# DVE splits the heads' outputs and ScalarE copies the high parts of the weights in the output projections of a two-batch attention and FFN layer

### Which function is being tuned?

```python
q = rms_norm(h @ Wq + bq, gq); k = rms_norm(h @ Wk + bk, gk); v = h @ Wv + bv
attn = softmax(einsum('bhqd,bhkd->bhqk', q, k) * 128 ** -0.5)
out = einsum('bhqk,bhkd->bhqd', attn, v)          # (2, 512, 32 * 128)
x = layernorm(h + out @ Wo + bo)
gate, up = x @ (Gw + Gb Ga).T, x @ (Uw + Ub Ua).T
y = layernorm(x + (silu(gate) * up) @ (Dw + Db Da).T)
```

### What does the change do?

The low part of each output of the heads from the fifth on is made by DVE, just ahead of the low parts of its weights; it was made by GpSimd. The high parts of the weights from the second four of heads on are copied by ScalarE, after each pair of outputs; DVE copied them. GpSimd keeps the low parts of heads 1 to 3, which now count on a semaphore of their own, and the additions of the bias to the residual.

```diff
 # GpSimd
-                def oT_low(hh, m, early):
+                def oT_low(hh):
                     pool.wait_ge(oT_hi_ready, h0 + hh + 1)
-                    hi, lo = oT_buffers(m, early)
-                    nc.gpsimd.tensor_tensor(lo, qs[:, hh, :], f(hi), ALU.subtract).then_inc(oT_ready, 1)
+                    hi, lo = oT_buffers(hh, True)
+                    nc.gpsimd.tensor_tensor(lo, qs[:, hh, :], f(hi), ALU.subtract).then_inc(oT_early, 1)
...
-                for m in range(4):
-                    oT_low(4 + m, m, False)
                 pool.wait_ge(res_in, 32 * (b + 1))
                 for c in range(TC):
-                    for m in range(4):
-                        oT_low(4 * (c + 2) + m, m, False)
                     nc.gpsimd.tensor_tensor(slots[:, c, :], slots[:, c, :], bo_rows[:, :], ALU.add)\
                         .then_inc(res_ready, 1)
-                with pool.Fori(TC + 2, PAIRS // 2) as p:
-                    for m in range(4):
-                        oT_low(4 * p + m, m, False)
 # ScalarE
+                def wo_high(p, i):
+                    use = (use0, use1)[i](b, "merge") + p
+                    act.wait_ge(w_in[i], 16 * (use + 1))
+                    for part in range(2):
+                        dst = qk_hi[0][:, part, :] if i else flat(w_hi[0], part)
+                        nc.scalar.activation(dst, flat(w_stage[i], part), ACT.Copy).then_inc(w_hi_ready[i], 1)
+
                 def oT_high_four(p):
                     for m in range(4):
                         act.wait_ge(oT_used, (HEADS - 1) * b + 4 * p + m - 3)
                         oT_high(4 * p + m, m)
+                        if m % 2:
+                            wo_high(p, m // 2)
 # DVE
                 def split_wo(p, slabs=(0, 1)):
                     for i in slabs:
-                        dve.wait_ge(oT_used, (HEADS - 1) * b + 4 * p - 2 + 2 * i)
-                        split_slab(i, (use0, use1)[i](b, "merge") + p, *((qk_hi[0], qk_lo[0]) if i else ()))
+                        for m in range(2 * i, 2 * i + 2):
+                            hh = 4 * p + m
+                            dve.wait_ge(oT_hi_ready, h0 + hh + 1)
+                            hi, lo = oT_buffers(m, False)
+                            nc.vector.tensor_tensor(lo, qs[:, hh, :] if isinstance(hh, int) else
+                                                    qs[:, bass.ds(hh, 1), :].rearrange("p a n -> p (a n)"),
+                                                    f(hi), ALU.subtract).then_inc(oT_ready, 1)
+                        for part in range(2):
+                            w_low(i, (use0, use1)[i](b, "merge") + p, part, *((qk_hi[0], qk_lo[0]) if i else ()))
 # TensorE, at the head's first chunk
-                            pe.wait_ge(oT_ready, (HEADS - 1) * b + hh)
+                            pe.wait_ge(*((oT_early, 3 * b + m) if early else (oT_ready, (HEADS - 4) * b + hh - 3)))
```

More of the change, by code:

```diff
@@ L187, in layer_kernel @@
         oT_first = sem("oT_first")
+        oT_early = sem("oT_early")
         oT_ready = sem("oT_ready")
@@ L469, in _ @@
                         wv_low(use0(b, "merge"), c)
-                oT_low(1, 1, True)
+                oT_low(1)
                 pool.wait_ge(p_ready, TC * HEADS * (b + 1))
@@ L476, in _ @@
                     pool.memset(lb_f[:, :, :], 0.0).then_inc(lora_zero, 1)
-                oT_low(2, 2, True)
-                oT_low(3, 3, True)
-                for m in range(4):
-                    oT_low(4 + m, m, False)
+                oT_low(2)
+                oT_low(3)
                 pool.wait_ge(res_in, 32 * (b + 1))
                 for c in range(TC):
-                    for m in range(4):
-                        oT_low(4 * (c + 2) + m, m, False)
                     nc.gpsimd.tensor_tensor(slots[:, c, :], slots[:, c, :], bo_rows[:, :], ALU.add)\
                         .then_inc(res_ready, 1)
-                with pool.Fori(TC + 2, PAIRS // 2) as p:
-                    for m in range(4):
-                        oT_low(4 * p + m, m, False)
                 for c in range(TC):
```

### What does the profiler show before the change?

One profiled execution on the slowest core, in us unless ns is written; L12 is line 12 of the kernel. 1 busy time (PEld: TensorE's weight loads), 2 busy tenths in 40 slices (PEclk: granted clock), 3 DMA queues, 4 the chain that ended last, 5 costly groups with the idle time before them and its releaser, 6 DMA issues.

```text
span 1395.6 us, 24523 instructions
## 1 busy us (share of the span) xinstructions
PE 1380.7 (99%) x7339; PEld 1176.4 (84%) x7339; DVE 979.8 (70%) x2198; ACT 785.0 (56%) x1479; POOL 566.7 (41%) x639
## 2 busy tenths in 40 slices
PE   8999999999999999999999999999999999999998
PEld 7888888888888888888888888888888877888886
DVE  5555578888888886685555888888888787554324
ACT  4444467777777762234444677777777623333322
POOL 4555553233333327645555532333233466222212
PEclk9999999999999999999999999999999999999999
DMA  4333310110011023333333100110110253411002
GB/s 138 90 99 96 91 45 15 30 30 27 18 30 30 15 81 139 105 121 92 103 90 104 33 16 29 30 30 15 30 30 21 88 152 110 147 43 58 12 1 91
DMA packets 74479, 88.15 MB, mean 63 GB/s; under 512 B 4976, under 2 KB 59968, under 8 KB 74448
## 3 DMA queue, kind: packets, MB, share of 16 engines
q1 hardware_dynamic: 73808, 85.66, 20.0%
q0 software_dynamic: 640, 2.10, 0.4%
HBM read 83.55 MB, written 4.19 MB: 63 GB/s over the span
## 4 chain that ended last, share of the span: by engine, by line
PE 93%; DVE 3%; issue 1%; DMA 1%; POOL 0%; SPq 0%; ACT 0%; DVEq 0%; ACTq 0%; POOLq 0%
PE bank L1083 24%; PE bank L1085 23%; PE bank L1084 23%; PE bank L1195 8%; PE bank L1175 4%; PE bank L1171 4%; PE bank L1170 4%; DMA w_stage<-wo 1%; DVE w_lo L758 0%; DVE qk_lo L758 0%; PE bank L1105 0%; DVE qk_hi L753 0%; DVE gu_lo L809 0%; DMA slots<-xT 0%; DVE pT_lo L912 0%
## 5 line engine op out<-in xcount | busy, mean ns | idle before, releaser
L570 ACT ACTIVATE slots<-slots,neg_max,rq 128x512 f32<-128x512 f32 x256 | 208.5, 815 | 102.5 <-POOL neg_max L432 100.0
L417 POOL TENSOR_TENSOR slots<-slots 128x512 f32<-128x512 f32 x128 | 184.4, 1441 | 156.3 <-ACT slots L549 155.7
L912 DVE TENSOR_TENSOR pT_lo<-bank,pT_hi 128x512 fp32r<-128x512 f32 x256 | 176.3, 689 | 91.7 <-ACT pT_hi L576 91.7
L753 DVE CAST w_hi<-w_stage 128x512 fp32r<-128x512 f32 x224 | 100.2, 477 | 159.8 <-PE bank L1085 152.3
L1083 PE MATMUL bank<-xT_hi,w_hi 128*128 128x512 f32 x508 | 198.8, 391 | 0.5 <-DVE w_lo L758 0.5
L1084 PE MATMUL bank<-xT_lo,w_hi 128*128 128x512 f32 x508 | 197.8, 389 | 0.0
L1085 PE MATMUL bank<-xT_hi,w_lo 128*128 128x512 f32 x508 | 197.6, 389 | 0.0
L758 DVE TENSOR_TENSOR w_lo<-w_stage,w_hi 128x512 fp32r<-128x512 f32 x160 | 176.3, 1143 | 0.0
L894 DVE CUSTOM_DVE_ANT_0 slots<-bank,rk_rows 128x512 f32<-128x512 f32 x256 | 175.5, 687 | 0.5 <-issue 0.5
L576 ACT ACTIVATE pT_hi<-bank 128x512 fp32r<-128x512 f32 x256 | 145.0, 593 | 51.8 <-PE bank L1195 50.6
L425 POOL TENSOR_TENSOR qk_lo<-ks,qk_hi 128x512 fp32r<-128x512 f32 x64 | 84.2, 1316 | 166.6 <-ACT qk_hi L564 166.6
(11 more groups left out here) (162 smaller groups left out, 3092.5 us busy)
## 6 DMA issues: line engine op xcount, KB each, us to landing
w_stage<-wk SPq DMA_DIRECT2D x32, 512.0 KB, 3.8
w_stage<-wq SPq DMA_DIRECT2D x32, 512.0 KB, 3.8
w_stage<-wv SPq DMA_DIRECT2D x32, 512.0 KB, 3.8
w_stage<-wo SPq DMA_DIRECT2D x32, 512.0 KB, 3.4
gu_stage<-gate_w SPq DMA_DIRECT2D x5, 512.0 KB, 4.2
gu_stage<-up_w SPq DMA_DIRECT2D x5, 512.0 KB, 5.1
wd<-down_w SPq DMA_DIRECT2D x1, 2560.0 KB, 12.6
slots<-xT SPq DMA_DIRECT2D x2, 1024.0 KB, 6.3
```

The source lines that it names most:

```text
L417: nc.gpsimd.tensor_tensor(acc, acc, slots[:, 6 + u % 2, :], ALU.add).then_inc(sq_added, 1)
L570: nc.scalar.activation(slots[:, s, :], slots[:, s, :], ACT.Exp, bias=neg_max[:, s:s + 1], scale=rq[:, c:c + 1], accum_out=row_sum[:, s:s + ...
L912: nc.vector.tensor_tensor(pT_lo[:, j % 2, :], bank[2 + j % 2][:, :], f(pT_hi[:, j % 2, :]), ALU.subtract).then_inc(pT_ready, 1)
```

### How long did it take before?

| | |
|---|---|
| time, median of 3 runs | 1397.21 us (1396.91 to 1397.61) |
| profiled execution, its own time | 1397.37 us |
| its span | 1395.6 us |
| granted TensorE clock, mean | 0.998 |
| PE busy | 1380.7 us (99%) |
| DVE busy | 979.8 us (70%) |
| ACT (ScalarE) busy | 785.0 us (56%) |
| POOL (GpSimd) busy | 566.7 us (41%) |
| the chain that ended last | PE 93%, DVE 3%, issue 1%, DMA 1% |

### What did the forecast say?

The prediction took TensorE to set the pace in both merges, with four waits for DVE worth 3.6 us as all there was to win. Less 0.9 us of losses gave 2.7, taken as 2.5: 1394.7 us, range 1393.4 to 1397.2.

### What happened to the run time?

New time over old: 0.9978, so close to no change.

The changed kernel takes 1393.63 us (median of 14 runs, 1392.95 to 1396.92), the kernel before 1396.80 us in the same sessions (14 runs): a ratio of 0.9978 with a 95% interval of 0.9970 to 0.9986, so 2.0 to 4.2 us faster, most likely 3.1 us, or 3.2 us between the medians.

What follows compares the result with a forecast made beforehand.

Steps and rivals of the forecast that it cites:

- the 0.2% mark: Bound of 2.8 us on the whole time; chances: faster by over it 0.38, within 0.58, slower by over it 0.04.
- The four waits: Second merge (output projection): TensorE waits for DVE's low parts of weights, costing 0.75, 0.7, 0.7 and 1.5 us, together 3.6.
- A subtraction takes DVE 0.68 us alone: DVE in the merges: up to 1.78 us beside GpSimd's; without those, eight subtractions a four should take 5.5 of 11 us.
- the fourth wait: Second merge, slab wanted at 1171.1 us: DVE ends near 1171.3, as ScalarE's weight copies precede x1's; 0.4 us left.
- a freed slab: Merges: one output copy and two weight copies on ScalarE, then a subtraction, take about 3.2 of 5.5 us.
- the next slab of that kind: Second merge, after the fourth wait's slab: 0.3 us left as loss.
- The first slab of each output projection: Start of each merge: the slab now waits for ScalarE's end of attention, 0.1 us lost at each.
- GpSimd's subtractions leave the output projection: Merges: GpSimd keeps only four additions a batch there, so DVE's subtractions are no longer stretched.
- The sum: Whole kernel: 3.6 less 0.9 is 2.7 us won, taken as 2.5, giving 1394.7 us.
- the 0.9 us allowed for losses: Merges: 0.4 us at the fourth wait, 0.3 at the next slab of that kind, 0.1 at each merge's first slab.
- The strongest way to end slower: Merges: in-order ScalarE blocks on weight loads; each first slab and the x1 copies come over 1 us late: 1400.0 us.

### Why was the prediction right, and which of its terms were not?

The prediction was 1394.7 us, 2.5 us won, in a range of 1393.4 to 1397.2; measured were 1393.63 us, 3.2 us below the 1396.80 of the kernel before. The measured ratio of 0.9978 lies just past the 0.2% mark, for which the prediction gave 0.38, against 0.58 for less; the interval holds both. The main cause is the one it named. In the second batch's output projection TensorE waited four times for DVE's low parts of weights, and DVE was late because GpSimd was subtracting beside it. With GpSimd's subtractions gone, four identical subtractions of DVE (`gu_lo`) fell from 1503 to 685 ns each, and the four waits disappeared. Two pairs of kernels show that it is the neighbour and not the amount of work. When GpSimd made 24 subtractions a batch that nothing read and nothing waited for, beside the otherwise same kernel, the time rose from 1393.74 to 1402.54 us. And a kernel in which ScalarE makes the weight copies as in the change, but GpSimd keeps the low parts of the outputs, took 1402.72 us: 9.1 us more than the changed kernel, though DVE has 56 subtractions fewer to do in it.

Point by point:

- **The four waits cost 3.6 us, and that is all that can be won.** Right. Against the second trace of the kernel before, whose start ran at the same clock, TensorE wins 0.7, 0.8, 0.7 and 1.5 us at the four places, 3.8 us together.
- **A subtraction takes DVE 0.68 us alone and up to 1.78 us beside GpSimd.** Right, and incomplete. `gu_lo` took 0.685 us after the change, and in the 6.4 us of GpSimd's additions one subtraction took 1.79 us and a pair 3.47 us. The Trainium skill, "SBUF — State Buffer", section "Who interferes with whom", says that a DVE instruction with two SBUF inputs contends with a GpSimd instruction that reads SBUF, and that one with at most one SBUF input does not, unless it runs in a 2-port perf mode. The traces agree on the first: `gu_lo`, with both inputs in SBUF, went from 1503 to 685 ns, and `x1T_lo`, with one input in PSUM, stayed at 682 and 686 ns. But DVE's copies of weights, with a single input in SBUF, were stretched as well, from about 0.42 us to 1.51 us each beside a GpSimd operation. No run shows in which mode they ran. The prediction did not price this: at the fourth wait a pair of copies had taken 1.84 us instead of 0.74.
- **Behind a freed slab, one output copy and two weight copies on ScalarE and a subtraction take about 3.2 us.** Too long: the terms named add up to 2.6 us (three times 0.63 and 0.68), and that is what the trace shows in the first output projection (547.13 to 549.69 us). It changed nothing, as both are well under 5.5 us.
- **The fourth wait keeps 0.4 us and the next slab of that kind 0.3 us, since ScalarE's weight copies delay the copies of x1.** These two terms were too large: no wait is left at either. The delay itself is real, as DVE stood idle 1.42 us for the first copy of x1, behind 1.04 us of weight copies. But DVE was through with the fourth slab at 1168.94 us, and TensorE took it at 1169.22. From ScalarE's start on the last output before it, DVE needed 5.9 us, where the prediction allowed 6.3:

```profile
1165.26 1.29 DVE L791 TENSOR_TENSOR x1T_lo<-bank,x1T_hi 128x512 fp32r<-128x512 f32 x2 [1.42 <-ACT x1T_hi L515]
1166.46 1.28 DVE L990 TENSOR_TENSOR w_lo<-qs,w_hi 128x512 fp32r<-128x512 f32 x2
1167.66 1.28 DVE L762 TENSOR_TENSOR qk_lo<-w_stage,qk_hi 128x512 fp32r<-128x512 f32 x2
```

  DVE's subtractions are drawn 0.68 us long but start every 0.60 us, so the six of them take 3.7 us and not 4.1. By that estimate the overlap of the drawn bars is most of the difference.
- **The first slab of each output projection costs 0.1 us, as it now waits for ScalarE's end of attention.** Too small: against the second trace of the kernel before, TensorE loses 0.2 us at each.
- **GpSimd's subtractions leave the output projection, and only four additions a batch remain there.** This was the step that failed. The number is right, but with the subtractions between them gone the four additions ran back to back for 6.4 us at the start of the second output projection, beside three subtractions of DVE, and TensorE lost 0.6 us on a slab for which the prediction had no term. With the additions spread over the heads as before, that wait was gone, and no wait for weights was left in that stage.
- **The sum.** Its nearness to the time is in part luck. Of the 0.9 us allowed for losses, 0.7 were not lost; 0.6 us went to the additions and 0.2 more than allowed to the first slabs. A further 0.7 us was lost at a `pT_lo` in the last head of attention (0.67 us of wait), where DVE's two copies before it took 2.70 us instead of 2.02, with a memset of GpSimd beside them in both traces. That code is unchanged, and of eight traces two show it, this one and the one with the idle subtractions; whether the change makes it likelier is open.
- **The strongest way to end slower: ScalarE blocks on loads, and the first slabs and the copies of x1 come over 1 us late.** It did not happen in the changed kernel: ScalarE waited once for a load of weights, 1.16 us at 1125.23 us, and TensorE did not. Two parts of it did happen where ScalarE copied and GpSimd still subtracted. There ScalarE waited 3.33 us for a load and TensorE 0.58 us after it, and TensorE waited 0.98 us for the first slab of each output projection. The copies of x1 were not what delayed it: the longest wait, 3.43 us, came after DVE had stood idle 3.83 us for ScalarE's weight copies and `gu_lo` had taken 6.9 us.

What stays open is the rest of the size. Traces with a like start are 2.2 us apart, the medians 3.2 us, and the interval of the ratio allows 2.0 to 4.2 us. The first pair of traces was 3.37 us apart, but 1.33 us of that lay in the first 15 us, in which the first trace has a stretch at a granted clock of 0.50 (1.2 GHz) that a second trace of the same kernel did not repeat. The Trainium skill, "TensorE: Matmul & The Clock Gate", section "What's actually happening", says that how many matmuls run slow at the start varies from run to run of one kernel. The two traces of the kernel before agree that it varies, the one at 0.50 and the other at 1.00 from 12 to 14 us; but in both the clock stood at 1.00 from 2 to 10 us, so here it was a later stretch that varied and not the first matmuls.

Which half of the change earned it: neither is shown to gain by itself. With the low parts moved to DVE alone, DVE still copying the weights, three of the four waits were gone and the fourth was down to a start 0.27 us late, but DVE's order and the unspread additions made three new ones, 0.57, 0.57 and 1.71 us, and the kernel took 1395.66 us, 0.9993 of the kernel before with an interval that holds 1. With DVE copying first and the additions spread, those three were gone and the fourth was back at 1.61 us. With ScalarE's copies alone the kernel was 5.9 us slower. Quieting GpSimd is therefore what removed the waits. ScalarE's copies take 0.74 us off DVE's chain at the tightest slab, where the changed kernel has 0.28 us to spare.

### What carries over to other kernels?

Before counting how busy an engine is, compare the minimum and the maximum of one and the same instruction: where DVE's two-input subtractions spread from 0.68 to 1.78 us beside GpSimd, work moved from GpSimd onto DVE can make DVE less busy (979.8 to 959.9 us here, with 56 subtractions more and 56 copies fewer). What stays on the neighbour should be looked at for when it runs: removing the work between four small additions bunched them, and the bunch cost 0.6 us where the spread ones cost nothing. Spreading is no rule either: with the copies left on DVE, a spread addition fell beside `gu_lo` and took 1.1 us from it. And a chain that is added up from drawn bars comes out too long where the next instruction starts before the bar ends. When two traces differ by tenths of a per cent, line up the starts of the same instructions on the bounding engine stage by stage, and profile the kernel before a second time, before giving the whole difference to the change.

### What did the runs show of the hardware that was not expected?

- An engine on which nobody waits can cost 8.8 us: 48 idle subtractions of GpSimd, 1.0 to 1.6 us each, by what they do to DVE beside them. In the traces 7.5 us of it lie in the second output projection. The same 24 subtractions in the first cost nothing, as TensorE waited nowhere there.
- It is not DVE's two-input instructions alone. Copies from fp32 to fp32r with one SBUF input took 1.51 us instead of 0.42 beside GpSimd's subtractions and additions, and a pair of them 2.02 and 2.70 us beside a memset of GpSimd.
- A wait can cost more than its length. After TensorE had waited 2.06 us, its granted clock stood at 0.50 (1.2 GHz) from 1168 to 1170 us and matmuls started every 0.43 us instead of 0.23; this cost about 1.6 us beyond the wait. The same followed the wait of 3.43 us (1.6 us). It did not follow the waits of 1.71 and 1.61 us, nor an idle stretch of 2.03 us at the start of the second trace of the kernel before.
